# Weight-scale diagonals on GpSimd, the fifth unit's last steps off VectorE, eight more keep-busy products, new sequences

**Trace summary.** One profiled execution on the slowest core, in us unless ns is written; L12 is line 12 of the kernel. 1 busy time (PEld: TensorE's weight loads), 2 busy tenths in 40 slices (PEclk: granted clock), 3 DMA queues, 4 the chain that ended last, 5 costly groups with the idle time before them and its releaser, 6 DMA issues. The chain is left out here.

```text
span 141.9 us, 2883 instructions
## 1 busy us (share of the span) xinstructions
PE 124.8 (88%) x820; PEld 100.7 (71%) x821; DVE 121.6 (86%) x298; ACT 92.7 (65%) x223; POOL 85.2 (60%) x154
## 2 busy tenths in 40 slices
PE   0087997999899989999999999999999999999840
PEld 0032784995796878779997768879868889998620
DVE  4699599999999999999999899998985194858993
ACT  4588879879999985688349942968192604432550
POOL 4369996999995778899299569210403200094090
PEclk9999999999999999999999999999999999999995
DMA  4868806767989499308401640000000000000124
GB/s 120 254 138 251 296 4 145 196 168 181 221 186 258 129 221 260 91 2 200 94 0 39 168 96 2 0 7 0 0 0 0 0 0 5 0 0 0 58 87 158
DMA packets 14032, 14.31 MB, mean 101 GB/s; under 512 B 2928, under 2 KB 11456, under 8 KB 14016
## 3 DMA queue, kind: packets, MB, share of 16 engines
q1 hardware_dynamic: 14016, 14.12, 38.0%
HBM read 4.68 MB, written 1.05 MB: 40 GB/s over the span
## 5 line engine op out<-in xcount | busy, mean ns | idle before, releaser
L604 POOL TENSOR_TENSOR kv<-kv,k_sb 128x256 f32<-128x256 f32 (+1 forms) x48 | 42.3, 915 | 2.0 <-DMA kv<-v_sb 2.0
L850 PE MATMUL bank<-xT,w 128*128 128x128 f32 (+1 forms) x240 | 39.2, 313 | 0.0
L850 PEld LDWEIGHTS bank<-xT,w 128*128 128x128 f32 x240 | 34.3, 191 | 4.7 <-issue 2.1
L654 ACT ACT_TABLE_LOAD x17 | 21.8, 1283 | 0.3
L1228 DVE TENSOR_TENSOR_SCAN kv<-bank,kv 128x256 f32<-128x256 f32 x32 | 21.3, 716 | 0.4 <-POOL kv L604 0.3
L1233 DVE TENSOR_TENSOR_SCAN kv<-bank,kv 128x256 f32<-128x256 f32 x32 | 20.7, 702 | 0.1
L1030 PE MATMUL bank<-w,hid 128*128 128x256 f32 x80 | 20.1, 382 | 0.0
L1255 DVE TENSOR_TENSOR qs<-kv,bank 128x1024 f32<-128x1024 f32 x16 | 19.0, 1213 | 0.8 <-PE bank L970 0.7
L557 POOL TENSOR_SCALAR var<-mv 128x1 f32<-128x1 f32 (+1 forms) x12 | 2.8, 229 | 25.0 <-DVE mv L1094 24.6
L1030 PEld LDWEIGHTS bank<-w,hid 128*128 128x128 f32 x80 | 14.0, 190 | 2.0 <-issue 0.4
L839 ACT ACTIVATE sil<-bank 128x256 f32<-128x256 f32 (+1 forms) x12 | 5.5, 456 | 12.8 <-PE bank L850 12.1
(11 more groups left out here) (126 smaller groups left out, 253.0 us busy)
## 6 DMA issues: line engine op xcount, KB each, us to landing
kv<-v_sb SPq DMA_DIRECT2D x32, 128.0 KB, 2.4
kv<-v_sb SPq DMA_DIRECT2D x16, 256.0 KB, 4.3
w<-L_attn_W SPq DMA_DIRECT2D x3, 640.0 KB, 5.5
x_in<-L_attn_x SPq DMA_DIRECT2D x4, 128.0 KB, 3.6
x_in<-L_attn_x SPq DMA_DIRECT2D x2, 256.0 KB, 4.5
out<-x_in SPq DMA_DIRECT2D x4, 128.0 KB, 2.1
out<-x_in SPq DMA_DIRECT2D x2, 256.0 KB, 2.4
w_in<-L_ffn_weight SPq DMA_DIRECT2D x1, 256.0 KB, 3.0
```

The costliest lines, as they stand in the source:

```text
L604: pool.tensor_tensor(slot, slot, keys, ALU.mult).then_inc(kv_ready, 1)
L654: act.preload_act_table_set(TABLES[s[1]])
L850: mm = pe.matmul(dst, weights[k], xT[:, k, tokens(u)], start=(k == 0), stop=(k == KC - 1))
```

**Old kernel.**

- median of 3 runs: 144.09 us (142.75 to 144.32)
- profiled execution, its own time: 143.67 us
- span of its trace: 141.9 us
- TensorE products busy: 124.8 us (88%)
- VectorE busy: 121.6 us (86%)
- ScalarE busy: 92.7 us (65%)
- GpSimd busy: 85.2 us (60%)
- mean granted TensorE clock: 0.989 of full speed

**Reference program.**

```python
x = x + 0.5 * ffn(layernorm(x))       # first quantised layer
x = x + attn(layernorm(x))            # rmsnorm, gated linear attention, SwiGLU
x = x + 0.5 * ffn(layernorm(x))       # second quantised layer, same weights

def ffn(x):                           # weight 256 x 256, x 2 x 512 x 256
    w_scale = max(abs(weight), axis=1) / 127;  w_q = round(weight / w_scale)
    x_scale = max(abs(x), axis=2) / 127;       x_q = round(x / x_scale)
    return (x_q @ w_q.T) * x_scale * w_scale + bias

def attn(x):                          # 16 heads, state of 8 x 16 per head
    q, k, v, g = xn @ Wq, (xn @ Wk) * 0.25, xn @ Wv, xn @ Wg + bg
    gk = log_sigmoid(xn @ Wkg1 @ Wkg2 + bkg2) / 16
    # step by step: S = S * exp(gk) + k v^T;  o = q S
    o = silu(g) * normalise_per_head(o)
    x = x + o @ Wo
    return x + (silu(xn2 @ W1) * (xn2 @ W3)) @ W2   # hidden width 704
```

**Patch.** GpSimd writes the two 128x128 diagonals of the weight's scale in place of ScalarE. The load of the quantised layer's weight and that of its bias are issued by ScalarE, ahead of its first table load, and no longer by the SP engine. The fifth unit's scaling and final addition in the second quantised layer leave VectorE: ScalarE multiplies by the token's scale (`lift`), GpSimd by the channel's scale and adds the rest (`lower`). Three more groups of keep-busy products, of 3, 2 and 3, stand in TensorE's list, all in the first quantised layer. All five lists are in a new order, in which some steps also change their engine (`skip`, `x2b`, `cen`, `round`, `mrs`, `xqT`).

```diff
 STAGES = {
     "sync": stages(
-        "x 0, weight, x 1, x 2, x 3, x 4, offset, wload wv, x 5, small, wload wq, wload wg, wload wl, wload wk, "
...
+        "x 0, x 1, x 2, x 4, x 3, x 5, wload wq, wload wv, wload wg, small, wload wk, wload wl, wload w1, wload "
...
     "gpsimd": stages(
-        "4, xp 1 3, xv 1 5, xs 1 2, xp 1 4, rho 0, xs 1 3, xs 1 4, wvc, xb 3, xb 4, xb 5, nm 1, nm 2, xp 1 5, "
-        "xs 1 5, rho 1, rho 2, gl 0, kv 0 0, kv 0 2, kv 0 4, kv 0 6, kv 0 1, kv 0 3, kv 0 5, kv 0 7, nm 3, gl 1, "
...
+        "xv 1 0, bias, wdiag, xp 1 0, xb 0, xb 1, xs 1 0, xv 1 1, xv 1 2, xp 1 1, xv 1 3, xb 2, xp 1 2, wvc, xv 1 "
+        "4, xs 1 1, xs 1 2, nbz, xv 1 5, xp 1 3, xp 1 4, xs 1 3, xb 3, xs 1 4, xb 4, xb 5, nm 1, nm 2, xp 1 5, gl "
+        "0, xs 1 5, kv 0 0, kv 0 2, kv 0 4, kv 0 6, kv 0 1, nm 3, kv 0 3, kv 0 5, kv 0 7, gl 1, rho 0, rho 1, kv "
...
+        "4, xs 2 5, lower 4"),
     "scalar": stages(
-        "cen 1 0, cen 1 1, wround, round 1 0, cen 1 2, wqT, xqT 1 0, ws, cen 1 3, kg1T, cen 1 4, round 1 1, round "
...
+        "cen 1 0, cen 1 1, wround 0, wround 1, round 1 0, cen 1 2, wqT, xqT 1 0, ws, cen 1 3, cen 1 4, round 1 1, "
...
+        "2 1, silu 5 1, silu 5 2, xqT 2 2, xqT 2 3, cen 2 5, xqT 2 4, round 2 5, lift 4, xqT 2 5"),
     "tensor": stages(
-        "wquant, wsum, xqT 1 0, gate1T, ffn 1 0, warm 5, xqT 1 1, xqT 1 2, gatew, xnT 1 0, ffn 1 1, ffn 1 2, kz "
-        "0, xqT 1 3, v 0, xqT 1 4, ffn 1 3, q 0, ffn 1 4, xqT 1 5, warm 4, ffn 1 5, xnT 1 1, xnT 1 2, v 1, kz 1, "
...
+        "wquant, xqT 1 0, wsum, ffn 1 0, gate1T, warm 5, xqT 1 1, warm 3, xqT 1 2, gatew, xnT 1 0, ffn 1 1, ffn 1 "
+        "2, kz 0, xqT 1 3, v 0, xqT 1 4, ffn 1 3, ffn 1 4, warm 2, xqT 1 5, q 0, warm 3, ffn 1 5, xnT 1 1, warm "
+        "4, xnT 1 2, v 1, kz 1, kz 2, v 2, q 1, g 0, g 1, g 2, sum 0 0, sum 0 1, xnT 1 3, q 2, var 0, xnT 1 4, v "
...
     "vector": stages(
-        "2 1, rec 2 4, ffn 2 0, ffn 2 1, inv 2 4, x2 5, bns 2 5, bna 2 5, scale 2 2, amax 2 5, rec 2 5, inv 2 5, "
-        "ffn 2 2, scale 2 3, scale 2 4, ffn 2 3, ffn 2 4, scale 2 5, ffn 2 5"),
...
+        "round 2 3, round 2 4, x2 5, bns 2 5, bna 2 5, scale 2 2, amax 2 5, rec 2 5, inv 2 5, ffn 2 2, scale 2 3, "
+        "ffn 2 3, scale 2 5, ffn 2 5"),
...
                 elif s[0] == "store":
                     u = s[1]
-                    sync.wait_ge(ffn_done[2], u + 1)
+                    sync.wait_ge(*((lowered, nth_lifted(u)) if u in LIFTED else (finished, nth_finished(u))))
...
+                elif s[0] == "wdiag":
+                    pool.wait_ge(wscale_ready, 1)
+                    for j in range(2):
+                        pool.tensor_scalar(wdiag[:, j, :], ident[:, :], wst[:, 2 + j:3 + j], 0.0, ALU.mult, ALU.add
+                                           ).then_inc(diag_ready, 1)
+                elif s[0] == "lower":
+
+                    u = s[1]
+                    pool.wait_ge(lifted, nth_lifted(u))
+                    pool.wait_ge(ws_ready, 1)
+                    mark(pool.tensor_tensor(cen[:, tiles(u), :], cen[:, tiles(u), :],
+                                            half_ws[:, :].unsqueeze(1).broadcast_to([P, count(u), D]), ALU.mult), s)
+                    pool.wait_ge(pool_step, made[s])
+                    pool.wait_ge(x2b_ready[u], 1)
+                    pool.tensor_tensor(x_in[:, tiles(u), :], xin[:, tiles(u), :], cen[:, tiles(u), :], ALU.add
+                                       ).then_inc(lowered, 1)
...
         @block.scalar
         def _(act):
+            act.dma_start(w_in[:, :, :], ffn_weight.rearrange("(j p) c -> p j c", p=P)).then_inc(w_loaded, 16)
+            act.dma_start(half_bias[:, :], ffn_bias.unsqueeze(0).broadcast_to([P, D])).then_inc(bias_loaded, 16)
             act.preload_act_table_set(TABLES["exp"])
...
-                    for j in range(2):
-                        act.activation(wdiag[:, j, :], ident[:, :], ACT.Copy, scale=wst[:, 2 + j:3 + j]
-                                       ).then_inc(diag_ready, 1)
...
+                elif s[0] == "lift":
+
+                    u = s[1]
+                    pb = complete(act, ("ffn", 2, u))
+                    act.wait_ge(xs_ready[2], u + 1)
+                    for i in range(count(u)):
+                        tile = first_tile(u) + i
+                        ins = act.activation(cen[:, tile, :], pb[:, i * D:i * D + D], ACT.Copy,
+                                             scale=xs[:, 1, tile:tile + 1])
+                    ins.then_inc(lifted, 1)
```

More of the change, by code:

```diff
@@ L104 @@
     "sync": stages(
-        "x 0, weight, x 1, x 2, x 3, x 4, offset, wload wv, x 5, small, wload wq, wload wg, wload wl, wload wk, "
[6 rows of a table removed]
-    "gpsimd": stages(
[10 rows of a table removed]
-    "scalar": stages(
[14 rows of a table removed]
-    "tensor": stages(
[12 rows of a table removed]
-    "vector": stages(
-        "pick, heads, spread, bns 0 0, bna 0 0, first, wmax, bns 0 1, wscale, bna 0 1, amax 1 0, winv, bns 0 2, "
[21 rows of a table removed]
[7 rows of a table added]
+    "gpsimd": stages(
[10 rows of a table added]
+    "scalar": stages(
[9 rows of a table added]
+        "table silu, k 5, silu 2 0, table exp, zln 5, table silu, silu 2 1, osq 3, table exp, a 5, rln 3, rstd 3, "
[4 rows of a table added]
+    "tensor": stages(
[12 rows of a table added]
+    "vector": stages(
+        "pick, heads, spread, bns 0 0, first, bna 0 0, wmax, bns 0 1, wscale, bna 0 1, amax 1 0, winv, rec 1 0, "
[21 rows of a table added]
 }
 ROTATING = (4, 5, 6, 7)
+LIFTED = tuple(s[1] for s in STAGES["scalar"] if s[0] == "lift")
 O_BANK, X2_BANK = 2, 3
@@ L314, in macaron_block @@
         xs_ready = [None, sem("xs1_ready"), sem("xs2_ready")]
-        ffn_done = [None, sem("ffn1_done"), sem("ffn2_done")]
+        ffn1_done = sem("ffn1_done")
+        finished = sem("finished")
+        lifted = sem("lifted")
+        lowered = sem("lowered")
         xb_ready = sem("xb_ready")
@@ L355, in macaron_block, with nth_lifted, nth_finished @@
         stored = sem("stored")
+        def nth_lifted(u):
+            return LIFTED.index(u) + 1
+        def nth_finished(u):
+            return sum(w not in LIFTED for w in range(u + 1))
         def emptied_by(key):
@@ L370, in emptied_by @@
             if kind == "ffn":
-                return ffn_done[key[1]], u + 1
+                if key[1] == 1:
+                    return ffn1_done, u + 1
+                return (lifted, nth_lifted(u)) if u in LIFTED else (finished, nth_finished(u))
             if kind == "xnT":
@@ L479, in _ @@
                         sync.dma_start(w2[LAST:P, FULL, :], W2[FULL * P:HID, :]).then_inc(loaded[name], 16)
-                elif s[0] == "weight":
-                    sync.dma_start(w_in[:, :, :], ffn_weight.rearrange("(j p) c -> p j c", p=P)).then_inc(w_loaded, 16)
-                elif s[0] == "offset":
-                    sync.dma_start(half_bias[:, :], ffn_bias.unsqueeze(0).broadcast_to([P, D])).then_inc(bias_loaded, 16)
                 elif s[0] == "small":
@@ L655, in _ @@
                 elif s[0] == "wround":
+                    j = s[1]
                     act.wait_ge(wscale_ready, 1)
-                    for j in range(2):
-                        act.activation(w_in[:, j, :], w_in[:, j, :], ACT.Identity, scale=wst[:, 4 + j:5 + j],
-                                       bias=rounder[:, 0:1]).then_inc(wq_ready, 1)
-                    for j in range(2):
-                        act.activation(wdiag[:, j, :], ident[:, :], ACT.Copy, scale=wst[:, 2 + j:3 + j]
-                                       ).then_inc(diag_ready, 1)
+                    act.activation(w_in[:, j, :], w_in[:, j, :], ACT.Identity, scale=wst[:, 4 + j:5 + j],
+                                   bias=rounder[:, 0:1]).then_inc(wq_ready, 1)
                 elif s[0] == "wqT":
@@ L1070, in _ @@
                     dve.reciprocal(wst[:, 4:6], wst[:, 2:4]).then_inc(wscale_ready, 1)
+                elif s[0] == "wround":
+                    j = s[1]
+                    dve.wait_ge(wscale_ready, 1)
+                    dve.tensor_scalar(w_in[:, j, :], w_in[:, j, :], wst[:, 4 + j:5 + j], ROUND, ALU.mult, ALU.add
+                                      ).then_inc(wq_ready, 1)
                 elif s[0] == "vsum":
@@ L1082, in _ @@
                     elif which == 1:
-                        dve.wait_ge(ffn_done[1], u + 1)
+                        dve.wait_ge(ffn1_done, u + 1)
                     else:
@@ L1182, in _ @@
                     dve.tensor_tensor(all_of(dst, u), all_of(base, u), pb[:, 0:count(u) * D], ALU.add
-                                      ).then_inc(ffn_done[st], 1)
+                                      ).then_inc(ffn1_done if st == 1 else finished, 1)
                 elif s[0] == "norm1":
```

**Effect.** Faster: a run takes 0.71% less time than it did.

| | before | after |
|---|---|---|
| median, timed side by side | 143.86 us | 142.5 us |
| ratio after/before, 95% interval | | 0.9929 [0.9904, 0.9954] |
| profiled execution, its own time | 143.67 us | 142.06 us |
| span of its trace | 141.9 us | 140.3 us |
| TensorE products busy | 124.8 us | 124.7 us |

The change takes 0.7% off, about 1.0 us. The medians lie 1.4 us apart, the two profiled executions 1.6 us. The kernel before spreads more: from 142.52 to 145.38 us, the kernel after from 142.06 to 142.79 us with one execution at 153.84.

A forecast was written before the change was run, and what follows sets the result against it. It took the wait for the first quantised unit, VectorE in the middle and a final chain of sixth-unit steps as bounds: 144.1 - 0.9 + 0.3 - 0.6 gives 142.9, likeliest 142.5 us with more reordering; range 140.3 to 144.4.

The forecast's parts named there:

- The fifth unit's new path: End: a ScalarE copy and two GpSimd operations, some 1.9 us, ending near 138.6 us, about with the sixth unit.
- The start: Up to the first scan: earlier weight load and moved diagonals gain 0.8 to 1.2 us, entered as 0.9.
- two rows: Start: VectorE's 0.72 us wait for the weight and ScalarE's 0.68 us on the diagonals, 1.4 us together.
- The weight load: Start: leaving on ScalarE's queue ahead of the x tiles, it addresses VectorE's 0.72 us wait.
- The diagonals: Start: ScalarE's 0.68 us on them feeds the first product; they go to GpSimd.
- The added products: First quantised layer: eight at 0.47 us, 3.7 us in all, mostly where TensorE waits; 0.3 us lost.
- The middle: VectorE is the bound, 12.00 busy of 12 us between 40 and 52; same work reordered, nothing counted.
- end term: Last 6 us: VectorE can start the sixth unit's scaling about 0.7 us earlier; 0.6 us counted.
- reordering may take some more of the waits: Whole kernel, no place named: moves the summed 142.9 us to a likeliest 142.5 us.
- the band within 1%: Whole kernel's time: within 1% of the kernel before, chance 0.34.
- The way to the other side: Second and third units' projections held up by 3.7 us, VectorE passing on half: 145.5 us; slower had chance 0.13.

**Why the prediction came near: the end, not the start.**

**The main cause is the new order of the end.** The kernel's old start with the new end alone took 142.57 us (ratio 0.9915 [0.9877, 0.9954]), as fast as the whole change (142.5 us, 0.9929 [0.9904, 0.9954]); the new start with the old end, timed on the same chip as the other half, took 143.54 us (0.9959 [0.9922, 0.9995]). In the traces the end is worth 0.50 + 0.66 − 0.28 = 0.88 us of the measured 1.0:

- *0.50 us, not forecast at all.* From the fourth unit's hidden layer to the last `down` product TensorE takes 33.12 us in place of 33.62. 0.34 of it lies in one place: before, four transposes were followed by the next product 0.56 us later, part of it a named wait for the last hidden part; after, two steps of the second quantised layer stand ahead of the last up-projection, eight down products run while the last hidden part is made, and the same transposes are followed after 0.22 us. The same work, in a better order; the old order kept 33.61 us under the new start, and the new order had 33.11 under the old one. Where the other 0.16 us lie wasn't isolated.
- *0.53 us, forecast as 0.6 to 0.7.* VectorE came to the sixth unit's scaling 0.74 us after its product was done; with the fifth unit's scaling and addition on ScalarE and GpSimd it comes 0.21 after. With those steps put back on VectorE the last steps took 6.91 us against 6.38. The mechanism was right. The fifth unit's new path was put at 1.9 us, ending about with the sixth unit; it took 2.06 us (135.25 to 137.31) and ended 0.53 us ahead of it.
- *0.13 us, not forecast.* The rest of 7.04 to 6.38: with the fifth unit on VectorE but the new order otherwise, the last steps took 6.91 us, 0.13 less than before.
- *0.28 us given back, not forecast.* The last addition is followed by the end 2.18 us later before and 2.46 after. The fifth unit's addition now ends at 137.31 us and the sixth's at 137.84, so two stores leave 0.53 us apart where it was 0.92. The traces with the fifth unit on VectorE show 2.15 to 2.21, those with it moved 2.44 to 2.54, and one 3.16. That the closeness of the stores is the reason is argued from this, not shown. So the move, the change's new code at this end, nets only about 0.2 us by these traces, and the order of the lists does most.

**The start was the largest term, 0.8 to 1.2 us, and its reasons failed.** It rested on two rows, a wait and a piece of work; both were there, and no gain from removing them shows.

- *The weight load.* VectorE had stood 0.72 us for the weight. On ScalarE's queue the weight comes in time, but the first x tile comes later: VectorE now stands 0.81 us for that, and the weight's reduction starts at 4.31 us, where it was 4.19. With the loads put back on SP's queue the first statistics ran at 2.84 us again. That kernel took 144.64 us (1.0057 [1.0029, 1.0085]): GpSimd's new list stood 4.58 us for the bias, with the diagonals behind it, and further on a small VectorE operation took 2.43 us; what each cost wasn't isolated. The early loads serve the new order, and a gain by themselves isn't shown.
- *The diagonals.* ScalarE's 0.68 us lay ahead of a step that waited for VectorE anyway: 0.58 us were idle behind them before (0.58 to 0.98 in the five traces with the old start), 0.74 are idle without them. The idle time shown at the very next row on that engine would have said it. With the diagonals back on ScalarE the kernel took 142.04 us (0.9819 [0.9755, 0.9884]): no loss. In that one trace they weren't hidden, as a late x tile had moved everything: the rounding began 0.45 us after what it needs, and even so no loss shows at the end.
- *What the start did gain* is small. From the third unit's statistics to the first product of the quantised layer it is 3.13 us in place of 3.80: VectorE's list has one statistics step less, of two operations and 0.73 us, ahead of `inv`, the inverse of the token scale, which ScalarE's rounding waits for. The x tiles take part of it back: those statistics begin at 6.21 to 7.57 us in the traces with the early loads, at 6.18 to 6.78 with the old start. The new start alone measured 0.4%, 0.6 us with an interval from 0.1 to 1.1. On top of the new end no gain of it shows (0.9929 with it, 0.9915 without it), only less spread: the executions lie between 142.06 and 142.79 us with it (one at 153.84), between 141.6 and 144.56 without it. The first scan 0.75 us earlier in the traced pair is not proof: with VectorE's short stall removed in the kernel before, the first scan came 1.09 us earlier in the trace and the time didn't move (144.11 us, 1.0013 [0.9971, 1.0054]).

**The added products were put at 0.3 us lost; no loss shows.** Without them the kernel took 142.87 us (0.99 [0.984, 0.9959]). They were priced at 0.47 us each, 3.7 in all; in the trace of the kernel after the eight took 2.7 us (1.30, 0.59 and 0.81 for the three groups). Two groups of four products behind them take 0.71 and 0.61 us, without them 1.06 and 0.88 in that trace; as a kernel without any of them showed 0.71 and 0.61 too, what they do to TensorE's pace stays open. In the time neither sign shows.

**The middle was put at nothing, and is:** 72.24 and 72.27 us.

So the forecast time of 142.5 us met the median in part by luck, with a start term of 0.9 us where the new start alone measured 0.6 and nothing shows on top of the new end, and an end term from which 0.5 us of reordering was missing; "reordering may take some more of the waits" was a hedge of 0.4 us for it and no reading of where. The forecast gain, 1.6 us from 144.1, is above the 1.0 us of the side-by-side ratio, and the measured 0.7% lies in the band within 1%, which had a chance of 0.34; more than 1% faster had 0.53. The way to the other side, added products holding up the projections, didn't occur.

**What to carry to other kernels.**

Before a removed step or wait is counted, look one row further on the same engine: idle time there that is named as a wait for another engine (here 0.58 us) means that in that execution the step was hidden, and its removal only lengthens the wait. Near the end of a kernel, where little work is left to hide a gap, look at each engine's order against the moment when the last inputs are ready; here an order that keeps TensorE in work at that moment gave 0.34 us, more than the 0.2 us net of a new way around a busy engine. And when two results finish closer together, look at what follows their stores: here 0.28 us more.

**What the hardware showed unexpectedly.**

**A two-element VectorE operation can stand for microseconds beside GpSimd.** With the loads on SP's queue, the operation on 128 x 2 elements started at 25.82 us and took 2.43, and GpSimd's run of five `kv` products (24.76 + 3.47 = 28.23) ended when it did. In the kernel before with one added group such an operation took 3.23 us, from 25.40 to 28.63, beside six products that ended at 28.60. In the kernel after, the same two operations took 0.47 and 0.77 us beside such a run:

```profile
23.06 3.46 POOL L612 TENSOR_TENSOR kv<-kv,k_sb 128x256 f32<-128x256 f32 x5
24.71 0.47 DVE L1141 TENSOR_SCALAR nvar<-mv 128x2 f32<-128x2 f32 x1
25.10 0.77 DVE L1142 TENSOR_SCALAR nvar<-mv 128x2 f32<-128x2 f32 x1
```

One element at a time, at the same place, they took 0.12 to 0.14 us. The Trainium skill, "SBUF — State Buffer", section "Who interferes with whom", says that an operation of this kind may take a port pair that VectorE shares with GpSimd, and that the one who comes second fully blocks for the other's whole instruction. The trace fits a block, though no run shows that the ports are its reason; and 2.43 us is longer than one of GpSimd's products (3.47 / 5 = 0.69 us), so here the block went on over several instructions.

**TensorE ran at some 0.6 of its later pace in rows whose clock column reads full.** The windows row of 18 to 19 us of the kernel before, then that of the kernel after, with the granted clock third from the end:

```profile
18.00:19.00 1.00, 1.00 (x6) 1.00 (x6) 1.00 (x4) 0.62 (x2) 1.00 (x2) 1.00 0.00 0
```

```profile
18.00:19.00 1.00, 1.00 (x10) 0.99 (x10) 0.98 (x3) 1.00 (x5) 1.00 (x1) 1.00 0.02 8
```

The column says 1.00, the upper of the two levels (2.4 GHz), in both, and so it does from 12 to 20 us. Yet the four products on `wk` took 0.98 us before (at 18.42) and 0.61 after (at 17.20). The groups were short in all six traces with at least one added group, and long in four of the five without. The fifth is the kernel before with one-element VectorE operations:

```profile
16.71 0.71 PE L850 MATMUL bank<-xT,gw 128*128 128x128 f32 x4
17.26 0.61 PE L850 MATMUL bank<-xT,wk 128*128 128x128 f32 x4
```

TensorE's busy time ahead of them doesn't tell the traces apart either: of the 3 us from 12 to 15 it was busy for 2.18 before (long groups), 1.85 in this kernel (short), 3.00 in the kernel after (short) and 3.00 in the kernel after without the added products (long). So the added products go with the short groups, but aren't needed for them, and the cause stays open. Here the durations show the pace, and the column doesn't.

**With a second queue loading from the start, the first x tile lands later.** With the weight and the bias issued on ScalarE's queue the first x tile's statistics ran at 3.46 to 3.66 us, in five kernels; with them on SP's queue, or the start of before, at 2.78 to 2.95, in six. The kernel after with only these loads put back on SP's queue has 2.84.
